# Shared down products of the second batch moved behind the expert loop, sends reordered, groups of two pairs from the fifth pair on

## The chip, the cores and the metric

One core of a Trainium2 chip runs the kernel. The metric is the device time of one execution in microseconds. A core has five engines that run their own instruction lists side by side and meet at semaphores: TensorE (PE in the profile; its weight loads are PEld), VectorE (DVE), ScalarE (ACT), GpSimd (POOL) and SyncE (SP). SP issues plain transfers, POOL the indirect ones that scatter rows by a list of addresses. Sixteen DMA engines move the data between DRAM and the on-chip memory (SBUF). Products are written to eight banks of PSUM.

## The reference, cut to what matters

The input is x, two sequences of 512 tokens with 256 channels. A first layer (a gated complex scan) and its residual come first; the change leaves it alone. The second layer is a mixture of 64 experts:

```
x = hidden.reshape(-1, 256)                                   # normalised tokens, 1024
probs = softmax(x @ gate_w.T)                                 # 64 experts
topk_w, topk_idx = top_k(probs, 6);  topk_w /= sum(topk_w)
h = silu(einsum('th,eih->tei', x, experts_w1))                # inner width 176
y = einsum('tei,ehi->teh', h, experts_w2)
routed_out = einsum('teh,te->th', y, combine)                 # six experts a token, by weight
g, u = split(x @ shared_gate_up.T, 2)                         # two shared experts, width 352
shared_out = (silu(g) * u) @ shared_down.T
out = x_in + layernorm(routed_out + shared_out)
```

## The kernel before, in words

Tokens stand in eight tiles of 128 (c = 0 to 7); tiles 0 to 3 are the first batch, 4 to 7 the second. The second batch goes through the first layer in two units, tiles 4, 5 and tiles 6, 7, so that the slots of the second unit are known later.

**Sends.** Each token's normalised row is sent by POOL (`send`, L546) to the slots of its six experts in the DRAM tensor x_slots; k = 0 to 5 counts a token's choices from its highest expert number down, so the experts that the loop visits first come from k = 5. The first batch's 24 sends are the list FIRST, the second batch's the list SECOND (L308); one send moves one choice of one tile. Three sends may be in flight. Ahead of the send with n == 8 POOL waits for the slots of the second unit (`slot_done` 3). SP loads the rows of expert e from x_slots (`load_rows`, L411) once the first `sends_for(e)` sends of SECOND have landed: fewer for experts 0 to 9, all 24 from expert 10 on. The few tokens for which this order does not hold are counted (`find_rare`) and would be computed in a slow branch behind the loop; it is not entered here.

**The expert loop.** A block is one expert's rows, up to 128 tokens; two blocks make a pair t (66 blocks, 33 pairs, one pair of them for experts with more than 128 tokens). For a pair TensorE transposes the rows (`turn_rows`, L1098), VectorE copies them out of the bank (`take_rows`, L1568) and writes the two lists of token addresses (L1575), which also free the row buffers; TensorE makes the first products (`main` L1048, `rest` L1058), ScalarE applies silu (L737, L738), TensorE the second products (`output`, L1077 and L1081), VectorE copies them (`take_output`, L1584) and POOL scatters them to y_rows in DRAM (L582). SP has eight buffers for rows: the load of block s + 8 waits for the token lists of block s. From s = 7 on it also issues, every third s and on the same queue, the weights of one of the pairs 16 to 31 (`load_pair`, L407, 752 KB). Everything is written out in a fixed order on each engine. QUADS = (6, 26) sets that order: pairs 0 to 5 go one at a time (a drain of TensorE signals their products), pairs 6 to 25 in groups of two, pairs 26 to 32 one at a time again. A group a turns the rows of pairs a + 2 and a + 3, makes `main` and `rest` of a and a + 1, and then the outputs of a - 2 and a - 1; the first group has no outputs to make, since those of the pair before it are made ahead of the loop.

**The shared experts.** Their gate and up products are made ahead of the loop (`gate_up`, L868). The down products of tile c (`shared_down`, three products, L909) of tiles 0 to 3 are made between other work of the first layer; those of tiles 4 to 7 between the counting of blocks (`counts`) and the first pair, around the turning of pair 0. ScalarE copies them to `work` (`keep_shared`, L671). VectorE works out block counts (`count_blocks`, L1423 to L1430) and the numbers for the pair of extra blocks (`find_extra`, `number_extra`) around the first copies of rows.

**The tail.** SP reloads y_rows by choice: ya[5], ya[4], ya[3] as soon as all scatters of those choices have landed, and when all have, the choices 2, 1, 0 in four quarters yb_in[0..3] of two tiles each (L499). VectorE adds choices 5 (L1613), 4 (L1654) and 3 (L1660) to the shared sums for all tiles; TensorE keeps busy with six warm products (L903), brings the sums of the last six tiles into the banks by an identity (L1182) and adds choices 2, 1, 0 by diagonal matrices of the weights (L1154; ScalarE made them, L743). For each quarter p VectorE then makes the statistics (L1210), sharpens a reciprocal square root that ScalarE begins (L591), ScalarE normalises (L598), VectorE adds the residual (L1650), and SP writes out.

The functions that the diff touches, and what calls them:

Of the kernel before, what the change touches and what calls it, by code (L numbers as in the profile page):

```python
# [14 lines left out]
P = 128  # L15
# [7 lines left out]
def moe_block(nc, x, w_act, w_rec, w_val, gate, pairs, w12, w2b, sgu, sd_a, sd_b, out):  # L23
# [28 lines left out]
    with ExitStack() as ctx:  # L52
# [46 lines left out]
        HIGH = (2, 3, 1, 0)  # L99
# [35 lines left out]
        old_rows, old_prob, old_key = (t.rearrange("p c w -> p (c w)") for t in (rows[:], prob, key[:]))  # L135

        def diag(c, k):

            n = LOW * c + k
            room, n = (old_rows, n) if n < 18 else (old_prob, n - 18) if n < 22 else (old_key, n - 22)  # L140
            return room[:, P * n:P * n + P]
# [119 lines left out]
        diag_done = sem("diag_done")  # L261
        high_done = sem("high_done")
# [8 lines left out]
        o_y = sem("o_y")  # L271

# [30 lines left out]
        def loaded(q):  # L303
# [4 lines left out]
        SECOND = (*((k, c) for u in (1, 2) for k in (5, 4, 3, 2) for c in UNIT[u]),  # L308
                  *((k, c) for k in (1, 0) for c in range(TB, NT)))
# [27 lines left out]
        QUADS = (6, 26)  # L337
# [171 lines left out]
        def _(pool):  # L509
# [77 lines left out]
        def _(act):  # L587
# [140 lines left out]
            for p in range(2, 4):  # L728
                keep_shared(p)
# [15 lines left out]

            act.wait_ge(ext_done, 1)
# [12 lines left out]
        def _(pe):  # L759
# [145 lines left out]
            def shared_down(c):  # L905

                for j, (_, rows) in enumerate(SC):
                    w = sda_sb[:, j, :] if j < 2 else sdb_sb[:]
                    mm = pe.matmul(bank[c // 2][:, C * (c % 2):C * (c % 2) + C], hidT[0:rows, j, P * c:P * c + P], w,  # L909
                                   start=(j == 0), stop=(j == 2))  # L910
                if c % 2 and c < NT - 1:
# [240 lines left out]
            def add_rows(k, c, rows):  # L1152

                return pe.matmul(in_sum(c), diag(c, BY_PE.index(k)), rows, start=(k == 1 and c == 0),  # L1154
                                 stop=(k == 0 and c % 2 == 1))
# [22 lines left out]
            keep_warm(bank[0], 6)  # L1178
            for n, p in enumerate(HIGH[0:3]):
                pe.wait_ge(high_done, 2 * n + 2)  # L1180
                for c in (2 * p, 2 * p + 1):
                    pe.matmul(in_sum(c), ident[:], work[:, c, :], start=(c % 2 == 0), stop=False)  # L1182
            for p in range(4):
                pe.wait_ge(yb_in[p], 16)
                for c in (2 * p, 2 * p + 1):
                    for k in BY_PE if p else BY_PE[1:]:
# [5 lines left out]
        def _(dve):  # L1192
# [28 lines left out]
            def sharpen(q, c0, n=TB, root=None):  # L1221
# [8 lines left out]
                dve.scalar_tensor_tensor(shift[:, cs], mv[:, cs, 0], -1.0, rstd[:, cs], ALU.mult, ALU.mult  # L1230
                                         ).then_inc(shift_done, 1)
# [189 lines left out]
            def count_blocks():  # L1421
                dve.wait_ge(count_ps, 1)
                link(dve.tensor_copy(total[:], count_b[:, 0:E]))  # L1423
# [5 lines left out]
                link(dve.tensor_reduce(rare_no[:], count_b[:, E:E + 6 * NT], AX.X, ALU.add))  # L1429
                dve.scalar_tensor_tensor(rare_no[:], rare_no[:], float(EXTRA + 1), upto[:, E - 1:E], ALU.mult, ALU.add  # L1430
# [300 lines left out]
```

## Time and profile before

| | us |
|---|---|
| median of three runs | 264.98 |
| lowest, highest | 264.45, 265.04 |
| the profiled execution | 264.43 |
| its span, first to last instruction | 262.3 |
| TensorE busy | 231.4 (88%) |
| VectorE busy | 178.4 (68%) |
| POOL busy | 120.3 (46%) |
| ScalarE busy | 87.5 (33%) |
| DMA: mean rate | 274 GB/s |
| TensorE's share in the chain that ended last | 49% |
| VectorE's share in it | 22% |
| DMA's share in it | 8% |

The busy shares are sums over stages that are bound by different things. The chain that ended last is followed back from the last instruction, at each step to what released it; it tells which engine or transfer was late at that place. Times below are from the start of the span. A granted clock of 1.00 is 2.4 GHz, 0.50 is 1.2 GHz.

### The profile page before, as it was taken

What the parts mean: (1) busy time and instruction counts of PE and PEld (TensorE: products, weight loads), DVE (VectorE), ACT (ScalarE), POOL (GpSimd) and SP (SyncE); (2) the same over time, 40 slices, a digit from 0 to 9 for tenths busy, and PEclk for the clock granted to TensorE, in tenths of its full rate; (3) what the DMA queues carried; (4) which work ended last, traced back from release to release, by engine and by line L of the source; (5) the groups of instructions that cost most, each with busy time, mean ns of one, the idle gap of its engine ahead of it and who ended that gap; (6) DMA issues with size and microseconds to landing.
All of it is one profiled execution on the core that took longest, in us unless ns stands there. A gap on an engine that the chain in (4) does not pass through costs nothing.

```text
span 262.3 us, 4393 instructions
## 1 busy us (share of the span) xinstructions
PE 231.4 (88%) x1431; PEld 177.0 (67%) x1431; DVE 178.4 (68%) x571; ACT 87.5 (33%) x214; POOL 120.3 (46%) x141
## 2 busy tenths in 40 slices
PE   6899999869568899988898999999999999976980
PEld 5784778534146766766667788888888877733870
DVE  3879999999999863864379688644544434577484
ACT  2599551359123433631101111133333121020042
POOL 8000000027757777777745066655555676560000
PEclk9999999998999999999999999999999999999797
DMA  6999999999933333466999999999969643685923
GB/s 194 378 373 369 371 348 402 421 416 414 416 119 112 112 124 106 167 213 203 252 367 341 375 350 290 344 392 300 367 193 356 254 151 85 239 257 212 377 101 115
DMA packets 34983, 72.00 MB, mean 274 GB/s; under 512 B 4560, under 2 KB 24592, under 8 KB 34576
## 3 DMA queue, kind: packets, MB, share of 16 engines
q1 hardware_dynamic: 29392, 55.68, 61.4%
q0 software_dynamic: 5568, 16.03, 16.2%
q8 instruction: 12, 0.20, 0.3%
q14 instruction: 11, 0.09, 0.1%
HBM read 44.89 MB, written 26.80 MB: 273 GB/s over the span
## 4 chain that ended last, share of the span: by engine, by line
PE 49%; DVE 22%; DMA 8%; PEld 7%; issue 7%; PEldq 3%; ACT 2%; POOL 0%; ACTq 0%; SPq 0%; DVEq 0%; POOLq 0%
PE bank L1081 10%; PE bank L1048 9%; PE bank L1077 6%; PE bank L1058 5%; PE bank L1098 4%; PE bank L835 3%; PEldq L764 3%; PE bank L818 3%; PE bank L826 3%; PEld bank L868 2%; DVE stats L1210 2%; DMA early<-x_slots 2%; DMA y_rows<-zbuf,token_i 2%; DMA w_all<-y_rows 2%; DVE hidT L1293 2%
## 5 line engine op out<-in xcount | busy, mean ns | idle before, releaser
L582 POOL DMA_INDIRECT y_rows<-zbuf,token_i x66 | 64.4, 975 | 46.8 <-DVE zbuf L1584 34.6
L546 POOL DMA_INDIRECT x_slots<-rows,slot_i x48 | 47.9, 998 | 66.8 <-DVE slot_i L1381 50.9
L1584 DVE COPY zbuf<-bank 128x256 f32<-128x256 f32 x66 | 24.9, 419 | 43.3 <-PE bank L1081 42.4
L737 ACT ACTIVATE sgu_sb<-bank 128x256 f32<-128x256 f32 x33 | 12.6, 383 | 92.3 <-PE bank L1058 74.7
L1081 PE MATMUL bank<-w_all,sgu_sb 128*128 128x256 f32 x128 | 33.7, 397 | 0.0
L1048 PE MATMUL bank<-work,w_all 128*128 128x128 f32 x256 | 32.5, 276 | 0.7 <-DVE work L1568 0.7
L1048 PEld LDWEIGHTS bank<-work,w_all 128*128 128x128 f32 x256 | 30.6, 192 | 1.4 <-issue 1.2
L1081 PEld LDWEIGHTS bank<-w_all,sgu_sb 128*128 128x128 f32 x128 | 22.5, 190 | 9.4 <-issue 7.3
L868 PE MATMUL bank<-x2nT,sgu_sb 128*128 128x256 f32 (+3 forms) x72 | 24.5, 486 | 5.0 <-DVE nt L1515 3.2
L1568 DVE COPY work<-bank 128x512 f32<-128x512 f32 x33 | 22.5, 684 | 9.1 <-PEq L764 8.3
L868 PEld LDWEIGHTS bank<-x2nT,sgu_sb 128*128 128x128 f32 (+1 forms) x72 | 13.0, 189 | 15.3 <-issue 12.6
L1077 PE MATMUL bank<-w_all,left 48*128 48x256 f32 x128 | 20.0, 411 | 2.1 <-issue 1.0
L1098 PE MATMUL bank<-ident,early 128*128 128x128 f32 x128 | 18.7, 275 | 2.0 <-DMA early<-x_slots 1.1
L1058 PE MATMUL bank<-work,w_all 128*64 128x128 f32 (+1 forms) x256 | 18.9, 280 | 0.0
L1098 PEld LDWEIGHTS bank<-ident,early 128*128 128x128 f32 x128 | 15.1, 141 | 5.3 <-issue 2.4
L1077 PEld LDWEIGHTS bank<-w_all,left 48*128 48x128 f32 x128 | 10.6, 186 | 6.8 <-issue 4.7
L1058 PEld LDWEIGHTS bank<-work,w_all 128*64 128x64 f32 (+1 forms) x256 | 13.4, 129 | 2.6
L835 PE MATMUL bank<-attw,early 128*128 128x256 f32 x64 | 14.7, 381 | 0.0
L591 ACT ACTIVATE rs<-ve 128x2 f32<-128x2 f32 (+1 forms) x13 | 2.6, 203 | 31.9 <-DVE ve L1219 31.6
L835 PEld LDWEIGHTS bank<-attw,early 128*128 128x128 f32 x64 | 11.9, 190 | 1.9 <-issue 0.5
L903 PE MATMUL bank<-attw,ident 128*128 128x512 f32 (+1 forms) x22 | 9.8, 579 | 0.9 <-DVE zbuf L1584 0.9
L844 PE MATMUL bank<-wval_sb,zbuf 128*128 128x256 f32 x32 | 7.7, 388 | 2.4 <-DVE nt L1519 2.3
(229 smaller groups left out, 367.5 us busy)
## 6 DMA issues: line engine op xcount, KB each, us to landing
w_all<-pairs SPq DMA_DIRECT2D x32, 752.0 KB, 9.6
x_slots<-hidT SPq DMA_DIRECT2D x8, 1152.0 KB, 12.3
early<-x_slots SPq DMA_DIRECT2D x64, 144.0 KB, 5.2
w_all<-y_rows SPq DMA_DIRECT2D x3, 1024.0 KB, 5.4
w_all<-y_rows SPq DMA_DIRECT2D x4, 768.0 KB, 6.9
y_rows<-zbuf,token_i POOLq DMA_INDIRECT x66, 4.8
x_sb<-x SPq DMA_DIRECT2D x4, 256.0 KB, 4.5
out<-work SPq DMA_DIRECT2D x4, 256.0 KB, 2.2
```

Source lines behind the costliest of these rows:

```text
L546: return pool.indirect_dma_start(x_slots, bass.IndirectOffsetOnAxis(ap=slot_i[:, c, k:k + 1], axis=0), rows[:, c, :], None)
L582: pool.indirect_dma_start(y_rows, bass.IndirectOffsetOnAxis(ap=token_i[:, s % 32:s % 32 + 1].bitcast(U32), axis=0), yS[:, s % 8, :], None) ...
L737: act.activation(hT[:, u, :], h[:, 0:2 * P], ACT.Silu).then_inc(h_done, 1)
L835: mm = pe.matmul(bank[c // 2][:, C * (c % 2):C * (c % 2) + C], xnT[:, k % KC, b, at:at + P], wrec_sb[:, k, :], start=(k == 0), stop=(k == ...
L868: mm = pe.matmul(product_in(n, g), sgu_sb[:, k, IS * g + at:IS * g + at + rows], x2nT[:, k, t0:t0 + width], start=(k == 0), stop=(k == KC ...
L1048: pe.matmul(h_b[t % 2][:, P * i:P * i + P], w[:, PK * k + P * i:PK * k + P * i + P], xT[:, t % 4, i, k, :], start=(k == 0), stop=(k == KC ...
L1058: mm = pe.matmul(h_b[t % 2][r:r + n, 2 * P:3 * P], w[:, at:at + n], xT[:, t % 4, i, k, :], start=(k == 0), stop=(k == KC - 1))
L1077: pe.matmul(y_b[2 * (t % 2) + i][:, 0:C], hT_r[r:r + IR, t % 4, :], weights(2 * t)[r:r + IR, PW2 + 2 * C:PW], start=True, stop=False)
L1081: mm = pe.matmul(y_b[2 * (t % 2) + i][:, 0:C], hT[:, t % 4, P * i:P * i + P], weights(2 * t)[:, PW2 + C * i:PW2 + C * i + C], start=False, ...
L1098: mm = pe.transpose(x_b[t % 2][:, at:at + P], src[:, P * k:P * k + P], ident[:])
L1568: dve.tensor_copy(xT[:, t % 4].rearrange("p i k t -> p (i k t)"), x_b[t % 2][:]).then_inc(xT_done, 1)
L1584: dve.tensor_copy(yS[:, s % 8, :], y_b[s % 4][:, 0:C]).then_inc(y_done, 1)
```

## The change

The list SECOND sends the choices 5, 4, 3 of each unit first and the choices 2, 1, 0 of all four tiles after that; blocks 0 to 3 wait for two sends fewer each, and the wait for the second unit's slots stands ahead of the seventh send. The down products of tiles 4 to 7 are made behind the loop, straight into the banks of the final sums, in the place of the six warm products, and ScalarE no longer copies them. VectorE's block counts are split: the two reads of the count bank come first, the rest behind the copy of pair 0's rows and further on between the next steps. The first group of the loop is that of pairs 4 and 5. In the tail TensorE also adds choice 3 for tiles 2 to 7 by six more diagonals (`diag3`, made by ScalarE behind the loop), and the first two tiles are summed by VectorE alone. The last quarter is normalised by VectorE, not by ScalarE. The slow branch clears `work` of tiles 4 to 7 first.

```diff
         FIRST = tuple((k, c) for k in range(TOPK)[::-1] for c in UNIT[0])
-        SECOND = (*((k, c) for u in (1, 2) for k in (5, 4, 3, 2) for c in UNIT[u]),
-                  *((k, c) for k in (1, 0) for c in range(TB, NT)))
+        SECOND = (*((k, c) for u in (1, 2) for k in (5, 4, 3) for c in UNIT[u]),
+                  *((k, c) for k in (2, 1, 0) for c in range(TB, NT)))
...
-                return (10, 12, 14, 14)[e] if e < WITHOUT[2] else 16
+                return (8, 10, 12, 12)[e] if e < WITHOUT[2] else 16
...
-        QUADS = (6, 26)
+        QUADS = (4, 26)
...
-                if n == 8:
+                if n == 6:
                     pool.wait_ge(slot_done, 3)
...
-            for p in range(2, 4):
-                keep_shared(p)
...
+            for c in range(2, NT):
+                act.activation(diag3(c), ident[:], ACT.Copy, scale=wk[:, c, 3:4]).then_inc(diag3_done, 1)
...
-                normalise(9 + p, in_work, in_sum if p else in_work, 2 * p, first=0, n=2)
+                if p < 3:
+                    normalise(9 + p, in_work, in_sum if p else in_work, 2 * p, first=0, n=2)
...
-                    if t == 0:
-                        pe.wait_ge(shared_in, 4)
...
+            pe.wait_ge(rank_read, 3)
+            turn_rows(0)
             pe.wait_ge(gu_mul, 9)
-            shared_down(4)
-            shared_down(5)
-            pe.wait_ge(rank_read, 3)
-            turn_rows(0, (0,))
-            shared_down(6)
-            turn_rows(0, (1,))
-            shared_down(7)
-            arrived(down_ps)
             main(0)
             rest(0)
             pe.wait_ge(count_read, 1)
...
-            keep_warm(bank[0], 6)
-            for n, p in enumerate(HIGH[0:3]):
-                pe.wait_ge(high_done, 2 * n + 2)
-                for c in (2 * p, 2 * p + 1):
-                    pe.matmul(in_sum(c), ident[:], work[:, c, :], start=(c % 2 == 0), stop=False)
-            for p in range(4):
+            for c in range(TB, NT):
+                shared_down(c, first=(c % 2 == 0), last=False)
+            for c in range(2, NT):
+                pe.wait_ge(high_done, c - 1)
+                pe.matmul(in_sum(c), ident[:], work[:, c, :], start=(c == 2), stop=False)
+            pe.wait_ge(diag3_done, NT - 2)
+            pe.wait_ge(ya_in[3], 16)
+            for c in range(2, NT):
+                pe.matmul(in_sum(c), diag3(c), ya[3][:, c, :], start=False, stop=False)
+            for p in range(1, 4):
                 pe.wait_ge(yb_in[p], 16)
...
+            dve.wait_ge(gu_mul, 9)
+            take_rows(0)
+            block_counts()
             find_extra()
-            take_rows(0)
-            number_extra()
             take_rows(1)
             take_output(0)
+            place_extra()
             take_rows(2)
+            number_extra()
             take_output(1)
...
+            def add_choice(k, of):
+
+                settle()
+                for c in range(2):
+                    mark(dve.scalar_tensor_tensor(work[:, c, :], of(c), wk[:, c, k:k + 1], work[:, c, :],
+                                                  ALU.mult, ALU.add))
+
             dve.wait_ge(ya_in[4], 16)
...
+            add_choice(3, lambda c: ya[3][:, c, :])
             dve.wait_ge(yb_in[0], 16)
-            for c in range(2):
-                mark(dve.scalar_tensor_tensor(work[:, c, :], yb[:, 2, c, :], wk[:, c, 2:3], work[:, c, :],
-                                              ALU.mult, ALU.add))
+            for k in BY_PE:
+                add_choice(k, lambda c: yb[:, k, c, :])
             settle()
             for p in range(4):
-                dve.wait_ge(sum_ps, p + 1)
-                if p == 0:
-                    link(dve.tensor_tensor(work[:, 0:2, :], sum_b[0][:].rearrange("p (c d) -> p c d", c=2),
-                                           work[:, 0:2, :], ALU.add))
+                if p:
+                    dve.wait_ge(sum_ps, p)
                 stats_of(in_sum if p else in_work, (2 * p, 2 * p + 1))
...
-                sharpen(9 + p, 2 * p, 2)
-            final_add(3)
+                sharpen(9 + p, 2 * p, 2, shifts=(p < 3))
+            for c in (6, 7):
+                mark(dve.tensor_scalar(work[:, c, :], in_sum(c), mv[:, c, 0:1], rstd[:, c:c + 1],
+                                       ALU.subtract, ALU.mult))
```

## Rows read from the trace of the kernel before

**Rows 1.** Chain of waits, 128 to 153 us: start, length, what.

```profile
138.85 5.95 DMA early<-x_slots
...
145.28 1.79 PE bank L1048 x16
...
151.95 1.12 PE bank L1048 x10
```

**Rows 2.** Timeline of POOL: start, length, engine, line, operation, count, idle before.

```profile
97.98 0.96 POOL L546 DMA_INDIRECT x_slots<-rows,slot_i  x1 [0.30 <-issue]
```

**Rows 3.** Timeline of VectorE at the third list of slots.

```profile
95.59 0.17 DVE L1381 TENSOR_SCALAR slot_i<-topk 128x12 uint32<-128x12 f32 x1
```

**Rows 4.** Timeline of SP's queue: block 10, a pair's weights, block 19.

```profile
123.95 0.33 SPq L411 DMA_DIRECT2D early<-x_slots  x1
...
126.78 0.44 SPq L407 DMA_DIRECT2D w_all<-pairs  x1
...
132.45 0.45 SPq L411 DMA_DIRECT2D early<-x_slots  x1
```

**Rows 5.** DMA issues at those three times; last column: us to landing.

```profile
early<-x_slots SPq DMA_DIRECT2D x1, 144.0 KB, 2.2
...
w_all<-pairs SPq DMA_DIRECT2D x1, 752.0 KB, 7.6
...
early<-x_slots SPq DMA_DIRECT2D x1, 144.0 KB, 7.3
```

**Rows 6.** Timeline of TensorE in the tail.

```profile
233.41 5.39 PE L903 MATMUL bank<-attw,ident 128*128 128x512 f32 x12 [0.94 <-DVE zbuf L1584]
240.96 4.43 PE L1182 MATMUL bank<-work,ident 128*128 128x256 f32 x12 [2.17 <-DVE work L1660]
...
252.25 1.89 PE L1154 MATMUL bank<-w_all,r 128*128 128x256 f32 x8
253.97 1.03 PE L1154 MATMUL bank<-w_all,key 128*128 128x256 f32 x4
```

**Rows 7.** Timeline of TensorE: products of pair 0, turning of 5, products of 6.

```profile
113.06 1.13 PE L1048 MATMUL bank<-work,w_all 128*128 128x128 f32 x8 [0.65 <-DVE work L1568]
...
128.49 0.60 PE L1098 MATMUL bank<-ident,early 128*128 128x128 f32 x4
...
140.08 1.95 PE L1048 MATMUL bank<-work,w_all 128*128 128x128 f32 x16
```

**Rows 8.** Busy time by stretch; last columns: TensorE's granted clock, DMA share, GB/s.

```profile
126.00:130.50 4.50, 4.05 (x36) 3.06 (x32) 1.52 (x4) 0.55 (x2) 3.61 (x6) 1.00 0.95 270
...
134.00:139.80 5.80, 5.16 (x35) 3.58 (x34) 4.19 (x11) 0.55 (x2) 3.41 (x4) 1.00 1.00 331
```

**Rows 9.** The same view of three stretches: length, then PE, PEld, DVE, ACT, POOL.

```profile
142.97:144.84 1.87, 1.07 (x8) 0.62 (x6) 1.57 (x4) 0.68 (x4) 0.00 (x0) 1.00 0.97 373
...
238.80:240.96 2.16, 0.00 (x0) 0.00 (x1) 0.94 (x3) 0.00 (x0) 0.00 (x0) 1.00 0.20 80
...
242.07:245.39 3.32, 3.32 (x10) 2.62 (x9) 1.81 (x6) 0.00 (x0) 0.00 (x0) 0.50 1.00 371
```

**Rows 10.** SP's queue and landing of the second quarter's load (L499).

```profile
240.76 0.48 SPq L499 DMA_DIRECT2D w_all<-y_rows  x1
...
w_all<-y_rows SPq DMA_DIRECT2D x1, 768.0 KB, 6.0
```

**Rows 11.** Timeline of ScalarE: two diagonals.

```profile
206.36 0.69 ACT L743 ACTIVATE r<-ident,wk 128x128 f32<-128x128 f32 x2
```

**Rows 12.** Timeline of VectorE in the tail.

```profile
244.79 0.88 DVE L1665 SCALAR_TENSOR_TENSOR work<-w_all,wk,work 128x256 f32<-128x256 f32 x2 [1.51 <-DMA w_all<-y_rows]
...
248.06 0.75 DVE L1210 BATCH_NORM_STATS2 stats<-work 128x6 f32<-128x256 f32 x2
...
250.24 0.76 DVE L1210 BATCH_NORM_STATS2 stats<-bank 128x6 f32<-128x256 f32 x2
...
257.72 0.16 DVE L1230 SCALAR_TENSOR_TENSOR shift<-mv,rstd 128x2 f32<-128x2 f32 x1
...
259.03 0.69 DVE L1650 TENSOR_TENSOR work<-work,x_sb 128x512 f32<-128x512 f32 x1 [1.15 <-ACT work L598]
```

More of the change, by code:

```diff
@@ L98, in moe_block @@
         BY_PE = (2, 1, 0)
-        HIGH = (2, 3, 1, 0)
         def scan_part(n, k):
@@ L134, in moe_block @@
         mean_w = rows[:, 0, 0:P]
-        old_rows, old_prob, old_key = (t.rearrange("p c w -> p (c w)") for t in (rows[:], prob, key[:]))
+        old_rows, old_prob, old_key, old_below = (t.rearrange("p c w -> p (c w)")
+                                                  for t in (rows[:], prob, key[:], below[:]))
         def diag(c, k):
@@ L140, in diag, with diag3 @@
             room, n = (old_rows, n) if n < 18 else (old_prob, n - 18) if n < 22 else (old_key, n - 22)
+            return room[:, P * n:P * n + P]
+        def diag3(c):
+            room, n = (old_key, c) if c < 4 else (old_below, c - 4)
             return room[:, P * n:P * n + P]
@@ L261, in moe_block @@
         diag_done = sem("diag_done")
+        diag3_done = sem("diag3_done")
         high_done = sem("high_done")
@@ L271, in moe_block @@
         o_y = sem("o_y")
+        o_w = sem("o_w")
         def scattered(s):
@@ L903, in keep_warm, with shared_down @@
                     pe.matmul(b[:, 0:width], ident[:], attw[:, 0:width], start=True, stop=True)
-            def shared_down(c):
+            def shared_down(c, first=True, last=True):
                 for j, (_, rows) in enumerate(SC):
                     w = sda_sb[:, j, :] if j < 2 else sdb_sb[:]
-                    mm = pe.matmul(bank[c // 2][:, C * (c % 2):C * (c % 2) + C], hidT[0:rows, j, P * c:P * c + P], w,
-                                   start=(j == 0), stop=(j == 2))
-                if c % 2 and c < NT - 1:
+                    dst = bank[c // 2][:, C * (c % 2):C * (c % 2) + C] if last else in_sum(c)
+                    mm = pe.matmul(dst, hidT[0:rows, j, P * c:P * c + P], w, start=(j == 0 and first), stop=(j == 2 and last))
+                if c % 2 and last:
                     mm.then_inc(down_ps, 1)
@@ L1152, in add_rows @@
             def add_rows(k, c, rows):
-                return pe.matmul(in_sum(c), diag(c, BY_PE.index(k)), rows, start=(k == 1 and c == 0),
-                                 stop=(k == 0 and c % 2 == 1))
+                return pe.matmul(in_sum(c), diag(c, BY_PE.index(k)), rows, start=False, stop=(k == 0 and c % 2 == 1))
             pe.wait_ge(h_done, 2 * NP)
@@ L1612, in choice_5 @@
                 for c in cs:
-                    mark(dve.scalar_tensor_tensor(ya[5][:, c, :], ya[5][:, c, :], wk[:, c, 5:6], work[:, c, :],
-                                                  ALU.mult, ALU.add))
+                    if c < TB:
+                        mark(dve.scalar_tensor_tensor(ya[5][:, c, :], ya[5][:, c, :], wk[:, c, 5:6], work[:, c, :],
+                                                      ALU.mult, ALU.add))
+                    else:
+                        mark(dve.tensor_scalar(ya[5][:, c, :], ya[5][:, c, :], wk[:, c, 5:6], None, ALU.mult))
             for t in range(QUADS[1], NP):
@@ L1650, in final_add @@
                 dve.tensor_tensor(work[:, cs, :], work[:, cs, :], x_sb[:, cs, :], ALU.add).then_inc(fin_dve, 1)
+            def add_choice(k, of):
+                settle()
+                for c in range(2):
+                    mark(dve.scalar_tensor_tensor(work[:, c, :], of(c), wk[:, c, k:k + 1], work[:, c, :],
+                                                  ALU.mult, ALU.add))
             dve.wait_ge(ya_in[4], 16)
-            for c in range(NT):
+            for c in range(2, NT):
+                dve.scalar_tensor_tensor(work[:, c, :], ya[4][:, c, :], wk[:, c, 4:5], ya[5][:, c, :],
+                                         ALU.mult, ALU.add).then_inc(high_done, 1)
+            for c in range(2):
                 mark(dve.scalar_tensor_tensor(work[:, c, :], ya[4][:, c, :], wk[:, c, 4:5], ya[5][:, c, :],
                                               ALU.mult, ALU.add))
-            settle()
             dve.wait_ge(ya_in[3], 16)
-            for p in HIGH:
-                for c in (2 * p, 2 * p + 1):
-                    dve.scalar_tensor_tensor(work[:, c, :], ya[3][:, c, :], wk[:, c, 3:4], work[:, c, :], ALU.mult, ALU.add
-                                             ).then_inc(high_done, 1)
-            dve.wait_ge(high_done, NT)
+            add_choice(3, lambda c: ya[3][:, c, :])
             dve.wait_ge(yb_in[0], 16)
-            for c in range(2):
-                mark(dve.scalar_tensor_tensor(work[:, c, :], yb[:, 2, c, :], wk[:, c, 2:3], work[:, c, :],
-                                              ALU.mult, ALU.add))
+            for k in BY_PE:
+                add_choice(k, lambda c: yb[:, k, c, :])
             settle()
             for p in range(4):
-                dve.wait_ge(sum_ps, p + 1)
-                if p == 0:
-                    link(dve.tensor_tensor(work[:, 0:2, :], sum_b[0][:].rearrange("p (c d) -> p c d", c=2),
-                                           work[:, 0:2, :], ALU.add))
+                if p:
+                    dve.wait_ge(sum_ps, p)
                 stats_of(in_sum if p else in_work, (2 * p, 2 * p + 1))
```

25 lines of the change are left out of this document (15 added, 10 removed).

## The prediction, made before the result was known

> **What bounds the kernel now.** I read the chain of waits first, then the timeline of each engine around its turning points, then the issues and landings of the transfers, then the granted clock by stretch. Up to 106 us the change touches nothing but the order of POOL's sends. From 145.28 us to the end of the loop the chain is TensorE alone, in a period of 6.67 us for a group of two pairs (145.28 to 151.95) [rows 1]. Ahead of that stands the one DMA piece of the loop's start, 5.95 us for rows of x_slots from 138.85 [rows 1]: the products of pair 8 (blocks 16, 17) start at 145.28 because the rows of blocks 20 to 23 have to be turned before them. So the loop's start is bound by the arrival of rows, the loop by TensorE, and the tail by the scatters, the reload of y_rows and then VectorE's row of statistics. I follow the change through these three.
>
> **Sends and first loads: nothing that lasts.** POOL still makes 24 sends for the second batch, back to back. The wait for the third list of slots now stands ahead of the seventh send, not the ninth; that send runs at 97.98, and the list is written from 95.59 on, 0.17 us long [rows 2, 3], so nothing waits, neither the sends behind it on POOL nor the scatters behind those. What comes earlier are the loads of blocks 0 to 3, by two sends each. The load of block 10 needs all 24 sends as before: issued at 123.95, 2.2 us to landing, so 126.15 [rows 4, 5]. SP's queue keeps its order.
>
> **Front of the loop.** Twelve shared products (24 instructions, since each f32 product is two; 0.215 us apart, since eight take 1.89 us and four 1.03 [rows 6]) are 5.2 us of TensorE ahead of the first pair, which starts at 113.06 [rows 7]. VectorE's list of counts no longer stands ahead of the first copy of rows either, and ScalarE's two copies of shared sums go. The first pair can start at 107.9 at best: between 0 and 5.2 us. I take 4.8, but it is spent in waits: the sends of blocks 4 to 9 pace the pairs 2 to 4, and pair 5, turned at 128.49 now [rows 7], cannot be turned before block 10's 126.15 and block 11 behind it. The lead there is 2 us at most, and it goes in the next step.
>
> **The group of pairs 4 and 5.** The loop's first group (now pairs 4 and 5, before 6 and 7) turns the two pairs ahead of its products and puts out no results; the second group turns pairs 8 and 9 first (blocks 16 to 19), makes its products, and only then puts out pairs 4 and 5. Before, pairs 4 and 5 were put out one by one while blocks 16 to 19 were on their way. So the results of pairs 4 and 5 (about half of 6.67) move from ahead of the products of pair 6 to behind them. When do blocks 16 to 19 come? Block 19 is issued at 132.45 and takes 7.3 us: 139.75; the products of pair 6 start at 140.08 [rows 4, 5, 7], so TensorE had filled the wait exactly. In the new order the load of block 19 can be issued some 3 us earlier, since pair 5 is taken earlier. But ahead of it in SP's queue are still the weights of the 17th pair, issued at 126.78 and 7.6 us under way, blocks 16 to 18 and another load of weights [rows 4, 5], and the DMA engines are busy 0.95 of the time from 126.0 to 130.5 and 1.00 from 134.0 to 139.8 [rows 8]. A row load that finds the queue free takes 2.2, this one 7.3: it waits for service, not for its issue. I therefore leave its landing at 139.75 (bounds: 0.3 us sooner, for two scatters that are no longer ahead of it; 3 us sooner, if the 7.3 belongs to the issue).
>
> Then pair 6 starts at 140.08 as before, but with the results of pairs 4 and 5 still to come, and the next group one full period later: 140.08 + 6.67 = 146.75, against 145.28 now. That is **+1.5 us** (1.2 to 1.8), and as TensorE alone sets the loop from there, it stays to the end. The drains that two pairs fewer need, at most a us or so, fall into the wait and give nothing.
>
> **The clock.** The rows of block 15 are issued just ahead of the weights at 126.78 and land 2.2 to 7.3 later [rows 4, 5], 129 to 134; I take 130.5. With a turning (0.3) and the products of two pairs (1.79 [rows 1] and about 1 for the rest) TensorE is done with pair 5 at about 133.8, an estimate, and then has only turnings until 139.8: a pause of nearly 6 us (3 to 7). The rows show what a pause does. After the empty stretch from 238.80 to 240.96 the granted clock was 0.50 (1.2 GHz) from 242.07 to 245.39, and twelve instructions took 4.43 us in place of 12 x 0.215 = 2.6, so 1.8 more; but in the stretch from 142.97 to 144.84, of which 1.07 was busy, it stayed at 1.00 (2.4 GHz) [rows 6, 9]. The bounds are therefore 0, and 3.6 for two such stretches; the long pause is nearest to the empty stretch. A part of the half-rate time may lie in the pause itself, so I take **+1.3 us**.
>
> The Trainium skill, page TensorE: Matmul & The Clock Gate, section "HAM oscillation — how this bites in real kernels", says that a product stream which waits for transfers between bursts gets its clock halved and pays for it after each wait. By that rule the 1.3 is due here; by the row at 142.97 it is not, and the sum would be 1.3 less. The rule speaks against beginning the groups early, since that turns busy time into one long wait.
>
> **The tail.** It starts when the last scatter has landed; the order there is unchanged, so it moves with the loop. TensorE's 12 shared products take the place of warm products that ran from 233.41 for 5.39 us [rows 6]; with the 12 instructions of identity and 12 of the fourth choice that is 48 x 0.215 = 10.3, from 233.41 to 243.7. The rows of the second quarter land at 240.76 + 6.0 = 246.76 [rows 10], so all of it is hidden with 3.0 us to spare; without that cover it would cost 5.2. The six new diagonals (0.35 us each on ScalarE [rows 11]) are ready 8 us before TensorE needs them. On VectorE the first pair of token tiles no longer waits for TensorE. From 244.79 it makes three rounds of two instead of one (0.88 each, 0.03 between): 247.5, and its statistics start there and not at 248.06: -0.5. The statistics of the second pair follow 2.18 later (248.06 to 250.24) at 249.7, when TensorE's sum is there (246.8 + 12 x 0.215 = 249.4). The last normalisation goes from ScalarE to VectorE: from 257.72 two tiles read from a bank (0.76, as for the statistics' two) give 258.5, where the addition starts at 259.03 now: -0.5 [rows 12]. Without more, the tail gains 1.06.
>
> But the 3.0 us to spare are an empty stretch longer than the 2.16 us after which the clock fell [rows 9]. If it falls again the three sums come up to 1.8 later, less the 0.3 that TensorE is ahead of VectorE: the tail is then 0.5 longer than now. Between -1.06 and +0.5 I take **-0.3**.
>
> **Sum.** 1.5 + 1.3 - 0.3 = +2.5. The profiled execution is 264.43 (a span of 262.3 and 2.1 around it), so 266.9; it lies 0.55 below the median of the runs, 264.98. I forecast 267.0.
>
> **The rivals.**
>
> *Rows come sooner.* The place is the landing of block 19. If a load issued 3 us earlier lands 3 us earlier (136.75), pair 6 starts at 137.1 and the next group at 143.8, 1.5 sooner than now; with the tail's -0.3 to -1.06 that is 262.1 to 262.6, faster. It decides from a landing at 137.2 on, where the 2.5 of the sum are gone. For it speaks that the load waits for a token copy of pair 5, which does come earlier; against it the DMA share of 1.00 and the weights ahead in the queue [rows 5, 8].
>
> *Clock stays up.* Rows as I say, but the turnings of blocks 16 to 18 keep the clock at 1.00 and the tail's pause passes too: +1.5 - 1.06 = +0.4, so 264.9, no difference. For it speaks the stretch at 142.97 [rows 9], against it that this pause is three times as long.
>
> *Two half-rate stretches.* The clock is at 0.50 for all of the products of pairs 6 and 7 and falls in the tail as well: 1.8 + 3.6 + 0.5 = +5.9, so 270.3 at the end of it.
>
> *The shared products are not hidden.* Were the first group's rows no bound, the change would give its 4.8 us at the front: 259.9. Block 10's landing at 126.15 against 128.49 excludes most of that; it shares the chance of the first rival.
>
> **How the numbers follow.** My forecast (rows as before, one fall of the clock in the loop's start, the tail either way) 0.52; two stretches 0.14; clock stays up 0.20; rows sooner, with the fourth, 0.14. About 0.8 us (0.3%) is what a measurement of this kernel tells from no change, 264.2 to 265.8. So slower 0.66, same 0.20, faster 0.14. The range reaches down to the case of the steady clock and up into that of two stretches: 264.3 to 269.3. The likeliest case alone gives 266.0 to 268.2.
>
> **What would show it.** Right: row loads of blocks 16 to 19 issued earlier but landed near 139.7; TensorE without products for over 4 us before the products of pair 6; a granted clock of 0.50 right behind that; the products of pair 8 at 146.7 or later; the first statistics of the tail 0.5 us closer to the landing of the first quarter, and no ScalarE step ahead of the last addition. Wrong: block 19 landing with its issue, the products of pair 6 before 138, or the full clock through the pause.

## The result: 1.4% slower

The changed kernel takes 268.38 us (median of four runs, 268.05 to 272.70), and runs of the kernel before beside them on the same chip took 264.72; the ratio is 1.0139, 95% interval 1.0096 to 1.0181. Disturbed runs are left out of every ratio below, so a ratio and the median of all runs need not agree, and three traces below (the new kernel with groups from pair 6, results first alone, the first filler) are of such runs and are read for places, not for times. The profiled execution took 268.05 with a span of 266.2, so 3.9 us of span are to be found.

The chain of waits of the changed kernel, where the loop starts (start, length, what):

```profile
130.75 8.33 DMA early<-x_slots
...
139.82 2.82 PE bank L1056 x16
...
147.52 1.79 PE bank L1056 x16
```

The load of block 19 is issued at 130.75, 1.7 us before its issue in [rows 4], and lands at 139.08, only 0.7 earlier. Lines have moved: L1056 is the first product of a pair (L1048 before), L1104 a turning, L1154 the tail's sums. The products of pair 8 start at 147.52, against 145.28 in [rows 1]: **+2.24 us**. Two things add up in that. The results of pairs 4 and 5 now stand behind the products of pairs 6 and 7. And the 16 first products of pairs 6 and 7 (the row at 139.82) take 2.82 us where the same 16 of pairs 8 and 9 (the last row) take 1.79.

The timeline of TensorE over the pause (start, length, engine, line, operation, tiles, count; in brackets the idle time before it and what ended that):

```profile
131.50 1.95 PE L1056 MATMUL bank<-work,w_all 128*128 128x128 f32 x16
133.38 1.09 PE L1066 MATMUL bank<-work,w_all 128*64 128x128 f32 x16
135.07 0.41 PE L1104 MATMUL bank<-ident,early 128*128 128x128 f32 x2 [0.61 <-DMA early<-x_slots]
...
139.13 0.69 PE L1104 MATMUL bank<-ident,early 128*128 128x128 f32 x2 [2.32 <-DMA early<-x_slots]
```

TensorE is done with pairs 4 and 5 at 134.47 and then only turns blocks as they land, until 139.6. The busy time by stretch shows the pause, the half clock behind it, and the same pair of stretches in the tail (length, then PE, PEld, DVE, ACT and POOL busy; granted clock, DMA share, GB/s):

```profile
134.50:138.50 4.00, 1.18 (x6) 0.60 (x6) 1.01 (x3) 0.57 (x3) 0.00 (x0) 0.99 1.04 408
138.50:141.80 3.30, 2.67 (x13) 2.67 (x14) 1.91 (x4) 0.00 (x0) 0.00 (x0) 0.50 1.05 412
...
247.70:251.00 3.30, 1.20 (x6) 1.07 (x7) 3.17 (x8) 0.00 (x0) 0.00 (x0) 1.00 1.05 396
251.00:254.60 3.60, 3.60 (x10) 2.85 (x9) 1.79 (x10) 1.29 (x3) 0.00 (x0) 0.53 0.55 206
```

In both places TensorE mostly waited for transfers (1.18 us busy of 4.00, 1.20 of 3.30), and right behind it the mean granted clock is 0.50 and 0.53, so all or nearly all of the stretch at 1.2 GHz instead of 2.4 GHz. The Trainium skill, page TensorE: Matmul & The Clock Gate, section "HAM oscillation — how this bites in real kernels", says that products which wait for transfers between bursts find the clock halved. The rows agree in both pauses of this execution; one later execution of the same tail, shown below, kept its clock.

The rest of the 3.9 us lies behind the loop, most of it in the tail. VectorE's timeline there, after and, for the one row that is not among [rows 12], before:

```profile
247.73 2.71 DVE L1675 SCALAR_TENSOR_TENSOR work<-w_all,wk,work 128x256 f32<-128x256 f32 x6 [4.37 <-DMA w_all<-y_rows]
250.48 0.75 DVE L1213 BATCH_NORM_STATS2 stats<-work 128x6 f32<-128x256 f32 x2
...
254.10 0.76 DVE L1213 BATCH_NORM_STATS2 stats<-bank 128x6 f32<-128x256 f32 x2 [1.37 <-PE bank L1154]
...
256.98 0.76 DVE L1213 BATCH_NORM_STATS2 stats<-bank 128x6 f32<-128x256 f32 x2 [0.38 <-PE bank L1154]
...
259.56 0.76 DVE L1213 BATCH_NORM_STATS2 stats<-bank 128x6 f32<-128x256 f32 x2
...
261.90 0.99 DVE L1700 TENSOR_SCALAR work<-bank,mv,rstd 128x256 f32<-128x256 f32 x2
262.93 0.69 DVE L1703 TENSOR_TENSOR work<-work,x_sb 128x512 f32<-128x512 f32 x1
```

The kernel before (the first row is POOL's last scatter):

```profile
234.46 0.96 POOL L582 DMA_INDIRECT y_rows<-zbuf,token_i  x1 [0.30 <-issue]
...
255.30 0.76 DVE L1210 BATCH_NORM_STATS2 stats<-bank 128x6 f32<-128x256 f32 x2
```

Step by step, from pair 8 to the last addition:

| stretch | before | after | difference |
|---|---|---|---|
| start to products of pair 8 | 145.28 | 147.52 | +2.24 |
| to the first quarter's rows | 99.51 | 100.21 | +0.70 |
| first quarter to first statistics | 3.27 | 2.75 | -0.52 |
| first to last statistics | 7.24 | 9.08 | +1.84 |
| last statistics to last addition | 3.73 | 3.37 | -0.36 |
| sum | 259.03 | 262.93 | +3.90 |

The second row, from pair 8 to the first quarter's rows, is in the transfers: the last scatter starts 2.25 later than before (236.71 for 234.46), just what the loop lost, and the rest arises between it and the landing of the first quarter. At the statistics VectorE waits for TensorE's sums at 254.10 and 256.98, where it waited for nothing before. The sums themselves, in the chain of waits of the changed kernel:

```profile
236.71 6.07 DMA y_rows<-zbuf,token_i
...
243.28 6.48 DMA w_all<-y_rows
...
249.80 9.74 PE bank L1154 x36
```

### The profile page after: what moved, and what is told of

Same layout as the page of the kernel before. It is cut to its first block, busy times and chain, and to the rows that moved or that the text cites. A ratio compares the mean times of both kernels' runs of the same rounds, so it can differ in the third digit from the quotient of the medians.

```text
span 266.2 us, 4371 instructions
## 1 busy us (share of the span) xinstructions
PE 230.6 (87%) x1423; PEld 178.2 (67%) x1423; DVE 176.7 (66%) x569; ACT 86.9 (33%) x216; POOL 120.2 (45%) x141
## 4 chain that ended last, share of the span: by engine, by line
PE 53%; POOL 16%; DMA 14%; issue 8%; DVE 7%; ACT 1%; SPq 0%; POOLq 0%; ACTq 0%; DVEq 0%
POOL x_slots L553 14%; PE bank L1087 10%; PE bank L1056 10%; PE bank L1083 6%; PE bank L1066 6%; PE bank L1104 5%; DMA early<-x_slots 4%; DMA x_slots<-rows,slot_i 4%; PE bank L1154 4%; PE bank L843 3%; PE bank L826 3%; PE bank L834 3%; DMA w_all<-y_rows 2%; DMA y_rows<-zbuf,token_i 2%; POOL y_rows L589 2%
## 5 line engine op out<-in xcount | busy, mean ns | idle before, releaser
L1056 PE MATMUL bank<-work,w_all 128*128 128x128 f32 x256 | 33.8, 284 | 1.0 <-DVE work L1579 1.0
L1056 PEld LDWEIGHTS bank<-work,w_all 128*128 128x128 f32 x256 | 32.3, 201 | 1.3 <-issue 1.2
L1104 PE MATMUL bank<-ident,early 128*128 128x128 f32 x128 | 19.9, 284 | 8.2 <-DMA early<-x_slots 7.2
L1104 PEld LDWEIGHTS bank<-ident,early 128*128 128x128 f32 x128 | 15.1, 144 | 12.7 <-issue 5.6
L843 PE MATMUL bank<-attw,early 128*128 128x256 f32 x64 | 16.4, 412 | 0.0
L843 PEld LDWEIGHTS bank<-attw,early 128*128 128x128 f32 x64 | 12.8, 206 | 2.3 <-issue 0.5
L1154 PE MATMUL bank<-w_all,rows 128*128 128x256 f32 x24 | 7.1, 467 | 3.5 <-DMA w_all<-y_rows 3.5
L918 PE MATMUL bank<-sda_sb,hidT 128*128 128x256 f32 x32 | 8.6, 389 | 1.3 <-DVE zbuf L1595 0.9
```

The costliest lines, as they stand in the source:

```text
L1056: pe.matmul(h_b[t % 2][:, P * i:P * i + P], w[:, PK * k + P * i:PK * k + P * i + P], xT[:, t % 4, i, k, :], start=(k == 0), stop=(k == KC ...
L1104: mm = pe.transpose(x_b[t % 2][:, at:at + P], src[:, P * k:P * k + P], ident[:])
```

## Experiments

**Which part costs the loop its time?** Two runs split the change: the old kernel with the new start of the groups, and the new kernel with the old one.

```diff
-        QUADS = (6, 26)
+        QUADS = (4, 26)
```

> The kernel before with groups of two from the fifth pair (QUADS = (4, 26)) and nothing else changed. My theory: this part alone costs the loop's start what the whole change cost it: block 19's rows come at 139 to 140 all the same, pair 8 starts at 146.7 to 148.0, and the time is 266.2 to 267.6. Rival, the early front: the pause arises only because the front runs ahead; then nothing changes, 264.7. Rival, drains saved: two pairs fewer with drains, 1.4 us less: 263.3.

> The changed kernel with groups of two from the seventh pair again (QUADS = (6, 26)), all else as changed. My theory: the 2.2 us that the products of pair 8 start later (147.5 against 145.3) come from the results of pairs 4 and 5 standing behind the late rows, and from the clock that falls in the pause. So pair 8 starts near 145.3 again and no stretch of 0.50 lies between 130 and 145; the tail keeps its fall of the clock or not: 265.0 to 266.5. Rival, the front: if the rows did not bind, the 4.8 us won at the first pair show now, 262 or less. Rival, the tail: if the loss is in the shared products behind the loop, it stays above 267.5.

The one line alone in the old kernel: median 268.71, above the 266.2 to 267.6 that I had expected, ratio 1.0108 (1.0042 to 1.0174). Its chain of waits:

```profile
131.50 7.91 DMA early<-x_slots
...
139.89 2.49 PE bank L1048 x16
142.38 1.90 PE bank L1058 x15
...
148.14 1.79 PE bank L1048 x16
```

Block 19 lands at 139.41, the two product stages of pairs 6 and 7 stretch to 2.49 and 1.90 us (1.79 and 1.02 at full clock), and pair 8 starts at 148.14. In this execution a second wait for rows follows, and pair 12 starts at 163.14, 1.66 later than two periods of 6.67 behind pair 8; no run tells whether that belongs to the change.

Everything but that line (the new kernel with 6): median 265.11 beside 264.52 before, ratio 0.9953 (0.9898 to 1.0007), no difference that can be told; the ratio rests on five of ten runs. Its chain of waits:

```profile
145.09 1.79 PE bank L1056 x16
...
246.80 9.65 PE bank L1154 x36
```

Pair 8 starts at 145.09, 0.2 from the old kernel's, and the first quarter's rows are there at 244.71 (244.79 before). So the start of the groups carries the loop's whole loss, and the early front, the reordered sends and the moved shared products bring the loop nothing. The tail's loss does not hang on it: its sums take 9.65 here as well, and the tail from the first quarter on is 0.89 longer than before (0.96 in the changed kernel).

**Is it the order or the clock?** First the order: the results of pairs 4 and 5 go ahead of the turning of pairs 8 and 9, on TensorE and VectorE; nothing else changes. The edit on TensorE:

```diff
+                if a == QUADS[0] + 2:
+                    output(a - 2, a - 1)
                 turn_rows(a + 2)
                 turn_rows(a + 3)
...
-                if a > QUADS[0]:
+                if a > QUADS[0] + 2:
                     output(a - 2, a - 1)
```

> The changed kernel, but the second group of the loop makes the results of pairs 4 and 5 ahead of turning pairs 8 and 9, on TensorE and VectorE alike; other groups as they were. My theory: the results (3 us) fill the pause, so they no longer stand behind block 19's rows; pair 8 starts at 144.5 to 145.8 and the clock stays up or falls later and shorter: 265.8 to 267.0. Rival, the clock alone: the order is free and only the half clock cost, then pair 8 starts at 146.5 with it gone, 147.5 with it there: 267.0 to 268.4.

The chain of waits of this version:

```profile
130.67 9.04 DMA early<-x_slots
...
140.19 1.79 PE bank L1056 x16
...
144.02 1.79 PE bank L1056 x16
```

Block 19 lands at 139.71, no earlier than in the changed kernel, but the wait for it now holds the results, the clock stays at 1.00 there, and pair 8 starts at 144.02: 3.50 before the changed kernel and 1.26 before the old one. Its times spread too far to tell a gain: median of all ten runs 266.36, ratio 0.9945 (0.9882 to 1.0008), and that ratio rests on the lowest three. What is shown is the place in the loop, not a gain in time.

**The clock in the loop, by itself.** The order is kept as changed, and products of the identity by zeros, which alter no result, are put into the pause. At first five of them stood together between the turnings of blocks 18 and 19 (the edit is cut to what matters).

```diff
...
-                turn_rows(a + 3)
+                if a == QUADS[0] + 2:
+                    turn_rows(a + 3, (0,))
+                    for _ in range(5):
+                        pe.matmul(bank[2][:, C:2 * C], ident[:], zeros[:], start=True, stop=True)
+                    turn_rows(a + 3, (1,))
+                else:
+                    turn_rows(a + 3)
```

> The changed kernel with five more products of the identity with zeros (2.2 us of TensorE, into an unused half of a bank) in the loop's pause, between the turning of blocks 18 and 19. My theory: the clock stays at 1.00 behind the pause, the products of pair 6 take 1.8 us and not 2.8 to 3.4, and pair 8 starts near 146.6 in place of 147.5 to 148.8; block 19's rows land at 139 to 140 as before; 0.9 to 1.7 us less, 266.7 to 267.5. Rival, the order is all: pair 8 near 147.5 with the clock up or down, 268.4.

This did not hold the clock up. TensorE's timeline of it:

```profile
137.01 4.01 PE L1135 MATMUL bank<-zeros,ident 128*128 128x256 f32 x10
140.85 0.38 PE L1104 MATMUL bank<-ident,early 128*128 128x128 f32 x2
141.07 1.95 PE L1056 MATMUL bank<-work,w_all 128*128 128x128 f32 x16
```

The granted clock was 1.00 up to 137.39 and 0.50 from there on, 0.4 us after the first of these products. The ten instructions took 4.01 us (0.40 each, where twelve of the same shape in a row, the identity in the changed kernel's tail, take 2.75, 0.23 each, at full clock), so block 19 was turned 1.7 us later than in the changed kernel and pair 8 started at 147.90. The median is 267.06; the ratio of 0.9927 rests on two of ten runs and is not used. The second try puts two products ahead of block 16, two ahead of block 17, one ahead of block 18 and five ahead of block 19; `fill(n)` makes n of them.

```diff
...
+                    for t, i, n in ((a + 2, 0, 2), (a + 2, 1, 2), (a + 3, 0, 1), (a + 3, 1, 5)):
+                        fill(n)
+                        turn_rows(t, (i,))
...
```

> The changed kernel with small products whose one operand is zeros placed through the pause itself: two ahead of the turning of block 16, two ahead of block 17, one ahead of block 18, five ahead of block 19; the output doesn't change. Theory (the granted clock falls at 138.5 because TensorE is nearly idle from 134.5 to 139, and this costs the 1.03 us by which the products of pair 6 took 2.82 and not 1.79): with work in the pause from its start the clock stays at 1.00 between 134 and 143, the products of pair 6 take 1.79 us, those of pair 8 begin at 146.5 (146.1 to 146.9) and not at 147.52, and the time is some 1 us below the changed kernel's: 266.5 to 267.5. Rival (the order alone delays pair 8): the clock stays up and pair 8 still begins at 147.3 or later, time 268 or more. Second rival: the clock falls all the same, as it did where the products came only at the end of the pause, and the time is 268 to 269.

Busy time by stretch, columns as above:

```profile
134.50:138.00 3.50, 3.50 (x20) 2.84 (x19) 0.77 (x2) 0.14 (x1) 0.00 (x0) 1.00 1.03 403
138.00:141.50 3.50, 3.25 (x24) 2.77 (x23) 1.43 (x4) 0.00 (x0) 0.00 (x0) 1.00 1.04 406
```

And its chain of waits:

```profile
129.53 9.92 DMA early<-x_slots
...
140.00 1.79 PE bank L1056 x16
...
146.66 1.79 PE bank L1056 x16
...
235.84 6.09 DMA y_rows<-zbuf,token_i
...
242.43 6.05 DMA w_all<-y_rows
...
248.53 11.00 PE bank L1164 x36
```

The clock stays at 1.00, the products of pairs 6 and 7 take 1.79, and pair 8 starts at 146.66 although block 19 landed 0.4 later (139.45). So the pause's idleness is what lowers the clock, and against the changed kernel's execution it costs 147.52 - 146.66 = 0.86; the other 1.38 against 145.28 is the order. The last scatter is also 0.87 sooner (235.84 for 236.71). But the time, 268.19 (ratio 1.0108, 1.0032 to 1.0184), was expected a microsecond lower. The last row says why: the tail's sums (L1164 here) took 11.00 us, 1.26 more than in the changed kernel, because the half clock lay over more of them (a mean of 0.55 from 250 to 255), and the last statistics start at 259.56 in both. Why it lay longer there stays open.

**The clock in the tail.** Three warm products, which alter no result, behind the diagonals of choice 3:

```diff
+            keep_warm(bank[0], 3)
```

> The changed kernel with three warm products (2.6 us of TensorE) in the tail's pause, behind the diagonals of choice 3. My theory: the clock stays at 1.00 there, the sum of the second quarter is ready 0.2 us before VectorE asks for it, and VectorE's wait of 1.37 ahead of its statistics goes: 1.3 to 1.7 us less, 266.5 to 267.0; the loop's start is unchanged (pair 8 near 147.5). Rival: the sums are late because the second quarter lands late (249.76); then the wait stays and the time too, 268.

Chain of waits:

```profile
140.13 3.42 PE bank L1056 x16
...
148.81 1.79 PE bank L1056 x16
...
237.99 7.72 DMA y_rows<-zbuf,token_i
...
252.50 8.05 PE bank L1154 x36
```

The sums take 8.05 and not 9.74, and first to last statistics take 7.40 (253.18 to 260.58) and not 9.08, so the clock costs the tail 1.68. The median is 267.07, ratio 1.0074 (1.0037 to 1.0110); in the profiled run the scatter took 7.72 to land.

The loop's code is that of the changed kernel, yet pair 8 starts at 148.81 here and not near 147.5 as expected: the half clock lies over more of the products (3.42 where the changed kernel had 2.82). From the first products of pair 6 to those of pair 8 it is 6.66 with the clock kept up (140.00 to 146.66), 7.70 in the changed kernel, 7.79 with `LOOP_AT = 10` (below), 8.25 with the one line alone and 8.68 here. So the fall in the loop costs 1.04 to 2.02 us, and how much differs from one execution to the next. Both sets of products together, those of the loop's pause and those of the tail's:

> The changed kernel with both sets of extra products of no effect: those through the loop's pause (clock there 1.00 and pair 8 at 146.66 when they stood alone) and the three in the tail's pause (the 36 sums 8.05 us and not 9.74 when they stood alone). Theory (of the 3.7 us that the change costs, the clock's two falls are 0.9 and 1.7, and the order of the group of pairs 4 and 5 is the rest): both come back together, 268.4 - 0.9 - 1.7 = 265.8, range 265.2 to 266.5, still 0.5 to 1.5 above before. Rival (what the loop gains, the tail takes back: with the products in the loop alone, the last scatter's landing was 6.09 us and the last statistics no sooner): about the time of the version with the warm tail alone, 266.6 to 267.5.

Median 265.92 of twelve runs, ratio 1.0037 (1.0007 to 1.0068), where 265.8 was expected: the two falls of the clock add up to 2.5 us of the 3.7. In its profile pair 8 starts at 146.70, 1.42 behind the old kernel, which is the order. That 1.4 us also remain of the whole time is in part chance, since the tail with its clock kept up is shorter than before (below) and the products are not free. Its chain of waits in the tail has no transfer in it:

```profile
234.83 7.05 PE bank L918 x24
241.88 2.59 PE bank L1191 x12
244.47 2.59 PE bank L1195 x12
247.06 2.58 PE bank L911 x6
249.63 7.78 PE bank L1164 x36
```

In this execution the first quarter was there at 244.15, earlier than in any other of this order, and the warm products (L911) were in the sums' way.

**Do rows that come sooner help?** In the changed kernel with `LOOP_AT = 10` for 7, SP's loads of weights begin three steps later in its queue, so the rows of the loop's start have less ahead of them (the expectations further down call this version's row loads earlier; it is the weights that come later).

> The changed kernel with each load of weights inside the loop issued one place of three later in SP's queue (LOOP_AT = 10): blocks 16 to 18 then stand ahead of the first of them and block 19 ahead of the second. My theory: row loads wait for service behind the weights, so block 19 lands 2 us sooner (about 2 us of all DMA engines for 752 KB), the products of pair 6 start at 136.8 to 137.8, pair 8 at 144 to 146 depending on the clock: 265.5 to 267.0. Rival, latency from the issue or from the scatters: landing at 139 to 140 as it was, 268.4.

Chain of waits:

```profile
129.96 7.75 DMA early<-x_slots
...
138.44 2.91 PE bank L1056 x16
...
146.23 1.79 PE bank L1056 x16
...
247.64 8.05 PE bank L1154 x36
```

Block 19 lands at 137.71, 1.4 earlier (2 expected), of which 0.8 is an earlier issue, and pair 8 starts 1.3 earlier, still at half clock behind the pause. The median is 265.88, ratio 1.0012 (0.9961 to 1.0064).

The last row matters for the tail. Its code is that of the changed kernel, without warm products, and TensorE stood idle for 2.67 us ahead of the sums; yet the clock stayed at 1.00 and they took 8.05. So the fall in the tail is frequent but not certain. Of the six profiled executions of this tail without warm products, five had sums of 9.65 to 11.00 us and this one 8.05; all six with them had 7.78 to 8.05. The idle time does not order the six: in the version with the first filler 2.32 us of it stood ahead of sums at half rate. From the first quarter's rows to the last addition this execution took 13.52, 0.72 less than before the change.

**Together.** Results first and the tail's warm products, without and with `LOOP_AT = 10`:

> The changed kernel with both repairs: results of pairs 4 and 5 ahead of turning pairs 8 and 9, and three warm products in the tail's pause. My theory: pair 8 starts near 144.0, 1.2 us sooner than before; the tail from the first quarter's landing is 0.5 us shorter than before up to the last statistics and 0.4 behind them: about 2 us less than before, 262.0 to 263.2. Rival: the gains of the loop are taken back at the last scatters' landing (5.6 to 7.7 us in the profiles so far), then 264 to 265.

> The same two repairs and the loads of weights one place later (LOOP_AT = 10). My theory: rows of blocks 16 to 23 land about 2 us sooner, the products of pair 6 start at 137.5 to 138.2 and pair 8 at 142.0 to 143.5: 1 us less than with the two repairs alone, 261.0 to 262.5. Rival: behind the pause the results or the copies of rows on VectorE bind, pair 8 at 144 as without: 262.0 to 263.2.

262.25, ratio 0.9873 (0.9832 to 0.9914), and **260.99, ratio 0.9858 (0.9798 to 0.9919): faster than both kernels**. That the second is faster than the first is not shown: their intervals overlap. Chain of waits of the second:

```profile
142.80 1.79 PE bank L1056 x16
...
231.99 5.73 DMA y_rows<-zbuf,token_i
...
244.27 8.05 PE bank L1156 x36
```

Is the earlier start of the groups worth anything in it? Two versions begin at pair 6 again (`QUADS = (6, 26)`), the first without and the second with results first:

> The changed kernel with the groups beginning at pair 6 again, three products of zeros' worth kept behind the third choice's diagonals to hold the clock through the tail's pause, and the second batch's loads begun two steps earlier; results stay behind the turnings as in the changed kernel. Theory (the group of pairs 4 and 5 costs time only because the results stand behind the turning that waits for block 19; where rows come sooner and the first results don't wait, it hardly matters where the groups begin): as fast as the version with results first, warm tail and early loads (260.99) within about 1 us: 260.5 to 262.5, pair 8 at 143 to 144.5. Rival (the group of pairs 4 and 5 is worth the drains that it saves, about 1.4 us, once its results come first): 262.5 to 264, pair 8 at 144.5 or later.

> The fastest version so far (results of the first group ahead of the next turning, warm tail, second batch's loads two steps earlier; ratio 0.9858) with the groups beginning at pair 6 and not 4, nothing else. Theory (once the first results come ahead of the wait for rows, the group of pairs 4 and 5 is worth the drains that it saves, some 1 to 1.4 us): 261.8 to 263, ratio 0.989 to 0.995, pair 8 at 143.6 or later against 142.80. Rival (where groups begin hardly matters then): 260.4 to 261.6, ratio 0.983 to 0.989.

263.53, ratio 0.9924 (0.9884 to 0.9963), and 262.50, ratio 0.9892 (0.9845 to 0.9938). Both lie on the side of "worth something", by 0.9 to 1.8 us (ratios 0.0034 and 0.0066 apart), but the intervals overlap, so this stays open. The start of pair 8 does not compare the last two as I had written it: where the groups begin at 6 with results first, the results of pairs 6 and 7 stand ahead of it. Pair 10 does: 150.02 there, 149.47 in the fastest version; at pair 12 the two traces are 1.53 apart (157.66 and 156.13), and still 1.52 at the last scatter, much like the medians (1.5). That is one execution of each.

## Why the prediction came out as it did

**Direction and size of the whole.** Forecast 267.0, measured 268.4, within the range and on the side that held most of the chance. The sum of +2.5 was added to the profiled execution, 264.43; from the median, 264.98, the forecast is only +2.0 (some of the rivals' times mix the two bases as well, by up to 0.3). The two profiled executions are 3.9 apart, 1.4 more than the sum: the tail is 1.26 above its term and the transfers ahead of it 0.70, for which there was no term, while the two terms of the loop came out 0.56 too high. The total is near in part because these cancel. Of the rival of two half-rate stretches the tail's half came true, the loop's did not.

**Sends and first loads: right.** The send behind the moved wait runs at 97.90, with 0.30 of ordinary issue time ahead of it, as in [rows 2].

**Front of the loop: right.** The first pair's products start at 108.27, 4.8 sooner than in [rows 7], and pair 5 is turned at 127.94, 0.55 sooner. The page's costliest groups show where the rest went: over the whole execution, TensorE's turnings were preceded by 7.2 us of waits for rows, 3.4 of them ahead of pair 5, as forecast.

```profile
L1104 PE MATMUL bank<-ident,early 128*128 128x128 f32 x128 | 19.9, 284 | 8.2 <-DMA early<-x_slots 7.2
```

In the kernel before, that was 1.1, all of it behind pair 5.

**The group of pairs 4 and 5: right in mechanism and size.** +1.5 forecast; +1.38 and +1.42 where the clock was kept up. The load was issued 1.7 sooner, not 3, and came 0.7 sooner, a little more than the bound of 0.3; it landed at 139.08, so the rival of rows that come sooner, which needed 137.2, falls. With results first pair 8 came 1.26 before the old kernel's, though pair 6 started at 140.19, as before the change: gone are the waits for blocks 20 to 23, which in the old kernel landed at 144.80 [rows 1]. Whether the saved drains, which I took to give nothing, have a part in that stays open.

**The clock in the loop: right in mechanism, and in size as far as it has one.** 1.3 forecast; 0.86 to 1.04 in the changed kernel's execution, 1.13, 1.59 and 2.02 in three others with the same order. The rival of the steady clock falls for the loop. A further fall, at 0.50 from 121.40 to 124.80 behind a wait of 2.34 at 119.73, was not foreseen; it lay ahead of the wait for block 19, and pair 5 was still earlier than before.

**The tail: the step that failed.** I took -0.3, between -1.06 without a fall of the clock and +0.5 with one; the table's last three rows make +0.96. The pieces were named rightly: first statistics -0.5 (measured -0.52), a fall of the clock in the pause (3.55 us without work before 249.80). Both cases do occur (-0.72 with `LOOP_AT = 10`, where the clock stayed up), but this execution had the fall, and 0.8 of the miss is that the term stood between the two. The other 0.46 are two terms that were mis-sized. I let the fall cost 1.8 less the 0.3 by which TensorE is ahead of VectorE. That lead exists at the second pair's statistics, but not at the last ones: with the clock kept up the sums end at 260.55 and the last statistics start at 260.58, so TensorE is the bound there and the fall counts in full (1.68, and 0.16 for the new bound, together the 1.84). And the last normalisation from a bank took 0.99 for two tiles, not the 0.76 of the statistics that I priced it by: -0.36 for -0.5. The remaining +0.70, the transfers from the last scatter to the first quarter's rows, is less than the spread of one scatter's landing from execution to execution.

**Shared products hidden in the tail: right.** They, the identity and choice 3 end at about 246.2 and the sums wait until 249.80.

## What to carry to other kernels

On an engine that works in a written order, work that is ready and is moved behind a wait for transfers cost twice here: its own time, which the wait used to hide, and the clock that fell in the emptier wait. Try putting such work ahead of the wait before putting in filler. Filler that stood through the pause from its start kept the clock up; filler at its end ran at half rate and delayed the work it was meant for. When a sum has a term that can go either way, carry both cases to the end rather than their middle. And when a lead of one engine over another is credited against a delay, follow it to the last place where the two meet, not the first.

## What the runs showed of the hardware that I had not expected

The last scatter, the same instruction with the same rows, took 5.39, 5.73, 6.07, 6.09 and 7.72 us from its start to its landing in profiled runs of versions above (the first is the one with `LOOP_AT = 10`). That is a spread of 2.3 us on the way to the end of the kernel, as much as the effects under study, and it is why the places in the trace decide more here than the medians of a few runs. The same holds for the clock: the same tail code kept 2.4 GHz in one execution and lost it in five.
